# One-hots of a counting sort written one pick at a time, contiguous, in batches of 8 with four buffers

### Which function is being tuned?

```python
probs = softmax(flat @ router_w.T)
topk_probs, topk_idx = top_k(probs, 2)
topk_probs = topk_probs / (sum(topk_probs) + 1e-9)
gates = einsum('nk,nke->ne', topk_probs, one_hot(topk_idx, 8))
h = silu(einsum('nc,ehc->neh', flat, w1)) * einsum('nc,ehc->neh', flat, w3)
out = einsum('ne,nec->nc', gates, einsum('neh,ech->nec', h, w2))
```

### What was edited?

The one-hots of one pick column are written by two instructions, with the slot part, and for the weights also the code, as per-partition scalars read from SBUF in fp32. Weights and moving operand become contiguous. A batch has 8 pick columns, and there are four buffers in place of two. The comparison and the multiplication by the code are one instruction, and the semaphore between them is gone; so is GpSimd's expanded count (L413). In the loop each column's scalar address is computed from the loop's register.

```diff
 GH = H // LN_GROUPS
 UNROLL = 3
 ROUNDS = NT // UNROLL
-HK_BATCH = 16
+HK_BATCH = 8
+HK_BUFS = 4
 HK = H * K
-HK_ROUNDS = HK // HK_BATCH // 2
+HK_ROUNDS = HK // HK_BATCH // HK_BUFS
 FLOAT_BIAS, FLOAT_MANTISSA = 127, 23
 EPS_CONV, EPS_FFN, EPS_GATE = 1e-6, 1e-5, 1e-9
-assert NT % UNROLL == 0 and HK % HK_BATCH == 0 and TILE == BANK and TAIL <= TP
+assert NT % UNROLL == 0 and HK % (HK_BATCH * HK_BUFS) == 0 and TILE == BANK and TAIL <= TP
 
 
 def metaformer_kernel(nc, x, Wa, ba, Wb, bb, Wg, bg, Wo, bo, router_w, w1, w2, w3, out):
@@ -127,10 +128,8 @@
         route_mem = xt
         x1_bf = a_mat[:, :, :].rearrange("p h c -> p (h c)").bitcast(BF16)
         ln2_bf = g_mat[:, :, :].rearrange("p h c -> p (h c)").bitcast(BF16)
-        count_up = x1_bf[:, 0:HK_BATCH * NHI]
-        place = x1_bf[:, HK_BATCH * NHI:HK_BATCH * (NHI + 2 * P)].rearrange(
-            "p (i l n) -> p i l n", i=2, n=HK_BATCH)
-        block_of = ln2_bf[:, 0:2 * HK_BATCH * NHI].rearrange("p (i s n) -> p i s n", i=2, n=HK_BATCH)
+        place = x1_bf[:, 0:HK_BUFS * HK_BATCH * P].rearrange("p (i n l) -> p i n l", i=HK_BUFS, n=HK_BATCH)
+        block_of = ln2_bf[:, 0:HK_BUFS * HK_BATCH * NHI].rearrange("p (i n s) -> p i n s", i=HK_BUFS, n=HK_BATCH)
 
         h_mem = a_mat[:, :, :].rearrange("p h c -> p (h c)")
         h_buf = [h_mem[:, c * TILE:(c + 1) * TILE] for c in range(CH)]
@@ -157,15 +156,16 @@
         iota_bf = sb("iota_bf", [P, NHI], BF16)
         pick_no = sb("pick_no", [P, NHI])
         power_i = sb("power_i", [P, H], I32)
-        code = sb("code", [P, H, K], BF16)
+        code = sb("code", [P, H, K])
         part_i = sb("part_i", [P, 1], I32)
         lane = sb("lane", [P, 1])
         rank_e = sb("rank_e", [P, E])
+        slot_parts = sb("slot_parts", [P, 2, HK])
         exp_n = sb("exp_n", [P, 4, E])
         j512 = sb("j512", [P, N // TILE])
 
-        lo_bf = squared[:, 0:HK // 2].bitcast(BF16)
-        hi_bf = squared[:, HK // 2:HK].bitcast(BF16)
+        lo_f = slot_parts[:, 0, :]
+        hi_f = slot_parts[:, 1, :]
         more = squared[:, HK:HK + E * (N // TILE)].rearrange("p (e j) -> p e j", e=E)
         sorted_f = squared[:, 512:512 + NHI]
         sorted_p = squared[:, 768:768 + NHI]
@@ -219,8 +219,6 @@
         s_rowst = sem("rows_stored")
         s_x1st = sem("x1_stored")
         s_x1bk = sem("x1_loaded_back")
-        s_cu = sem("count_up_ready")
-        s_one = sem("places_marked")
         s_oh = sem("onehots_ready")
         s_inv = sem("sorted_products")
         s_idx = sem("indices_ready")
@@ -408,10 +406,6 @@
                 g.tensor_tensor(group(rows, gr)[:, :, 0:C], group(ln2, gr),
                                 deviation[:, gr * GH:(gr + 1) * GH].unsqueeze(2).to_broadcast([P, GH, C]),
                                 ALU.mult).then_inc(s_rx, 1)
-
-            pool.wait_ge(s_x1st, 16)
-            g.tensor_copy(count_up.rearrange("p (s n) -> p s n", n=HK_BATCH),
-                          iota_bf[:, :].unsqueeze(2).to_broadcast([P, NHI, HK_BATCH])).then_inc(s_cu, 1)
 
 
 
@@ -705,32 +699,28 @@
                 link(v.reduce_sum(slot_f[:, :, k], rest, axis=AX_X))
             link(v.tensor_copy(slot_i, slot_f.rearrange("p h k -> p (h k)")))
             link(v.tensor_scalar(part_of, slot_i, P - 1, None, ALU.bitwise_and))
-            link(v.tensor_copy(lo_bf, part_of))
+            link(v.tensor_copy(lo_f, part_of))
             link(v.tensor_scalar(part_of, slot_i, P.bit_length() - 1, None, ALU.logical_shift_right))
-            link(v.tensor_copy(hi_bf, part_of))
-
-
-            def spread(ap, n):
-                return ap.unsqueeze(1).to_broadcast([P, n, HK_BATCH])
+            link(v.tensor_copy(hi_f, part_of))
+
 
             codes = code[:, :, :].rearrange("p h k -> p (h k)")
-            count = count_up.rearrange("p (s n) -> p s n", n=HK_BATCH)
 
             def onehots(r, i, first):
                 if not first:
-                    dve.wait_ge(s_inv, r * 2 + i - 1)
-                now = bass.ds(r * 2 * HK_BATCH + i * HK_BATCH, HK_BATCH)
-                v.tensor_tensor(place[:, i, :, :], count[:, 0:P, :], spread(lo_bf[:, now], P), ALU.is_equal).then_inc(s_one, 1)
-                v.tensor_tensor(block_of[:, i, :, :], count, spread(hi_bf[:, now], NHI), ALU.is_equal)
-                dve.wait_ge(s_one, r * 2 + i + 1)
-                v.tensor_tensor(place[:, i, :, :], place[:, i, :, :], spread(codes[:, now], P), ALU.mult).then_inc(s_oh, 1)
-
-            dve.wait_ge(s_cu, 1)
+                    dve.wait_ge(s_inv, (r - 1) * HK_BUFS + i + 1)
+                for u in range(HK_BATCH):
+                    n = bass.ds((r * HK_BUFS + i) * HK_BATCH + u, 1)
+                    v.tensor_scalar(place[:, i, u, :], iota_bf[:, 0:P], lo_f[:, n], codes[:, n], ALU.is_equal, ALU.mult)
+                    ins = v.tensor_scalar(block_of[:, i, u, :], iota_bf[:, :], hi_f[:, n], None, ALU.is_equal)
+                ins.then_inc(s_oh, 1)
+
+            dve.wait_ge(s_x1st, 16)
             dve.wait_ge(s_ry, LN_GROUPS)
-            for i in range(2):
+            for i in range(HK_BUFS):
                 onehots(0, i, True)
             with dve.Fori(1, HK_ROUNDS) as r:
-                for i in range(2):
+                for i in range(HK_BUFS):
                     onehots(r, i, False)
 
             tile_more = rest.rearrange("p h e -> p (h e)")[:, 0:NT * E].rearrange("p (t e) -> p t e", e=E)
@@ -992,18 +982,18 @@
             t_.matmul(ps[:, 3, :], ones[:, :], picks, start=True, stop=True).then_inc(s_cnt, 1)
 
             def sort(r, i, first, last):
-                pe.wait_ge(s_oh, r * 2 + i + 1)
+                pe.wait_ge(s_oh, r * HK_BUFS + i + 1)
                 for u in range(HK_BATCH):
-                    ins = t_.matmul(ps[:, 4, 0:NHI], place[:, i, :, u], block_of[:, i, :, u],
-                                    start=first and i + u == 0, stop=last and i * HK_BATCH + u == 2 * HK_BATCH - 1)
+                    ins = t_.matmul(ps[:, 4, 0:NHI], place[:, i, u, :], block_of[:, i, u, :],
+                                    start=first and i + u == 0, stop=last and i == HK_BUFS - 1 and u == HK_BATCH - 1)
                 ins.then_inc(s_inv, 1)
 
-            for i in range(2):
+            for i in range(HK_BUFS):
                 sort(0, i, True, False)
             with pe.Fori(1, HK_ROUNDS - 1) as r:
-                for i in range(2):
+                for i in range(HK_BUFS):
                     sort(r, i, False, False)
-            for i in range(2):
+            for i in range(HK_BUFS):
                 sort(HK_ROUNDS - 1, i, False, True)
```

### What does the profiler show before the change?

The page is one execution under the profiler, slowest core; times in us unless marked ns, Lnnn a source line. Parts: engine busy times, 40 slices in busy tenths (PEclk is TensorE's granted clock), DMA queues, the critical chain, the costliest instruction groups (busy, mean ns, idle before and its releaser), DMA issues.

```text
span 622.2 us, 8730 instructions
## 1 busy us (share of the span) xinstructions
PE 496.4 (80%) x2646; PEld 230.0 (37%) x2646; DVE 371.3 (60%) x599; ACT 210.3 (34%) x345; POOL 332.9 (54%) x348
## 2 busy tenths in 40 slices
PE   1489998406973999999898899898899799979804
PEld 1347868303531333333333233333333233323303
DVE  4842377798861666666565566566566565655516
ACT  1753205700000444444344344343434343434301
POOL 7000013700007577777777777777777777777430
PEclk9879896555555999999999999999999999999955
DMA  8520003042025332332423232323233332343048
GB/s 191 117 52 1 25 24 136 22 179 107 0 93 206 77 114 84 111 120 73 122 75 118 76 118 77 118 81 112 77 117 103 91 99 94 106 89 75 13 165 252
DMA packets 39043, 60.82 MB, mean 98 GB/s; under 512 B 20464, under 2 KB 25584, under 8 KB 38640
## 3 DMA queue, kind: packets, MB, share of 16 engines
q1 hardware_dynamic: 28784, 44.45, 21.0%
q0 software_dynamic: 10240, 16.13, 11.3%
HBM read 23.78 MB, written 13.76 MB: 60 GB/s over the span
## 4 chain that ended last, share of the span: by engine, by line
PE 38%; POOL 25%; DVE 14%; issue 12%; DMA 9%; ACT 2%; SPq 0%; POOLq 0%; DVEq 0%; ACTq 0%
POOL loop_mem L421 14%; PE ps L1030 11%; POOL y_rows_of_picks L427 11%; PE ps L1044 6%; PE ps L997 6%; DMA loop_mem<-token_rows,gather_idx 6%; PE ps L929 2%; PE ps L952 2%; PE ps L1015 2%; PE ps L917 1%; PE ps L969 1%; PE ps L918 1%; DMA arena<-x_dram 1%; DMA g_mat<-y_rows_of_picks 1%; DVE x_tile L770 1%
## 5 line engine op out<-in xcount | busy, mean ns | idle before, releaser
L519 ACT ACTIVATE loop_mem<-ps 128x512 f32<-128x512 f32 x195 | 116.5, 597 | 287.0 <-PE ps L1030 287.0
L421 POOL DMA_INDIRECT loop_mem<-token_rows,gather_idx x156 | 150.6, 966 | 113.6 <-DVE scatter_idx L765 63.5
L791 DVE TENSOR_TENSOR a_mat<-loop_mem,ps 128x512 f32<-128x512 f32 x195 | 134.1, 688 | 129.2 <-ACT loop_mem L519 124.9
L1030 PE MATMUL ps<-x_tile,w_ring 64*128 64x512 f32 x780 | 203.8, 624 | 0.9 <-DVE x_tile L770 0.8
L427 POOL DMA_INDIRECT y_rows_of_picks<-loop_mem,scatter_idx x156 | 152.3, 976 | 57.7 <-issue 45.1
L1044 PE MATMUL ps<-a_mat,w_ring 128*64 128x512 f32 x390 | 126.0, 617 | 1.0 <-DVE h_tail L785 1.0
L1030 PEld LDWEIGHTS ps<-x_tile,w_ring 64*128 64x128 f32 x780 | 68.4, 188 | 102.3 <-DVE a_mat L791 50.4
L1015 PE MATMUL ps<-ident,loop_mem 128*128 128x128 f32 x156 | 25.9, 289 | 41.5 <-DMA loop_mem<-token_rows,gather_idx 41.5
L402 POOL TENSOR_TENSOR g_mat<-a_mat,stat 128x1024 f32<-128x1024 f32 x4 | 7.6, 1900 | 85.0 <-DVE stat L634 85.0
L997 PE MATMUL ps<-g_mat,a_mat 128*128 128x156 bf16 x128 | 37.1, 470 | 14.1 <-DVE a_mat L726 14.1
L1044 PEld LDWEIGHTS ps<-a_mat,w_ring 128*64 128x64 f32 x390 | 23.2, 134 | 67.3 <-issue 43.1
(11 more groups left out here) (160 smaller groups left out, 448.2 us busy)
## 6 DMA issues: line engine op xcount, KB each, us to landing
w_ring<-w_all SPq DMA_DIRECT2D x39, 384.0 KB, 2.7
w_ring<-w_all SPq DMA_DIRECT2D x39, 192.0 KB, 3.3
token_rows<-arena SPq DMA_DIRECT2D x1, 4352.0 KB, 11.7
loop_mem<-L_ffn_w_dram SPq DMA_DIRECT2D x16, 160.0 KB
loop_mem<-token_rows,gather_idx POOLq DMA_INDIRECT x156
y_rows_of_picks<-loop_mem,scatter_idx POOLq DMA_INDIRECT x156, 2.2
arena<-x_dram SPq DMA_DIRECT2D x4, 512.0 KB, 8.3
x_rows<-a_mat SPq DMA_DIRECT2D x1, 2048.0 KB, 6.9
```

Of the source, the lines that this page charges most:

```text
L421: g.indirect_dma_start(x_rows[j][:, q, :], None, rows_dram, bass.IndirectOffsetOnAxis(ap=gather_idx[:, t, q:q + 1], axis=0)).then_inc(m_x[ ...
L519: a.activation(silu_buf[c % 2], ps[:, 2 * (c % 2), :], ACT.Silu).then_inc(m_s, 1)
L791: v.tensor_tensor(h_buf[c], silu_buf[c % 2], ps[:, 2 * (c % 2) + 1, :], ALU.mult).then_inc(m_hd, 1)
L1030: ins = t_.matmul(ps[:, bank, :], w13_ring[j][k, c * P:(c + 1) * P], x_tile[j][k, :], start=True, stop=True)
```

### How fast was the old version?

| what | us |
|---|---|
| time, median of 3 (lowest to highest) | 624.3 (624.22 to 624.73) |
| the profiled execution's own time | 623.92 |
| its span | 622.2 |
| VectorE from the first one-hot to the decoding's first instruction (141.76 to 182.73 of the span) | 40.97 |
| TensorE busy in 145.5 to 182.7 (128 matmuls) | 37.15 |
| VectorE busy in the same stretch | 28.19 |
| granted TensorE clock in that stretch | 0.50 |

### What was expected?

VectorE was to bound the sort: 128 pairs at 0.34 us take 43.5 us, the tile table adds 2.4 us, so decoding starts at 187.7 instead of 182.73, 5 us later. Forecast 629 us, range 617 to 644.

### Did it help?

Slower: a run takes 2.0% more time than it did.

The kernel takes 637.47 us after the change (median of four runs, 635.89 to 637.70) against 624.51 before: ratio 1.0202, 95% interval 1.0185 to 1.022, 13 us slower, about 2%. The profiled execution took 635.89 us, its span is 634.1 us, 11.9 us over the span before. The other three runs have spans of 635.7 to 635.9; the 1.6 us between them and the profiled one isn't explained here.

The account below looks back on a forecast made before the run.

Parts of the forecast that it names:

- slow register addresses: In the one-hots: register addresses hold up each VectorE instruction; a pair at 0.45 us makes the kernel 643 us.
- The main cause: In the sort: TensorE speeds up and VectorE becomes the bound, with 24 long instructions turned into 256 short ones.
- the price of the place instruction: In the one-hots on VectorE: each short instruction, place or block, costs 0.17 us, 0.34 us a pair.
- The exposed tile table: Behind the last one-hot on VectorE: the tile table, hidden behind TensorE before, adds 2.4 us.
- The loop behind it, which is unchanged, moves with it: Behind the decoding: the unchanged loop shifts by as much as the decoding does, 5 us later.
- GpSimd's expanded count, which goes away, was not on the path: In the sort: dropping GpSimd's expanded count changes nothing on the path; one-hots still begin at 141.76.

### Why the prediction had the direction right and the size wrong

The prediction forecast 629 us and the kernel took 637.5: slower, as forecast, but by 13.0 us where 4.5 were forecast. The time lies inside the stated range of 617 to 644, but that is luck: the upper end was there for slow register addresses (643 us), which the runs do not show.

**The main cause, and it was foreseen in kind.** The sort went from TensorE's pace to VectorE's. Before, 128 matmuls at 0.29 us set it, while VectorE needed only 0.23 us for each pick column: it wrote 16 columns with three long instructions, and the first two such groups start 3.65 us apart (141.76 to 145.41).

```profile
145.41 1.22 DVE L723 TENSOR_TENSOR a_mat<-a_mat,y_both 128x2048 bf16<-128x2048 bf16 x1
```

After, TensorE needs 0.15 us, but VectorE's 256 short instructions take 50.35 us, 0.393 for each column, and between its batches TensorE waits 28.9 us for them in all. With only the block one-hots (the moving operand) written by one long instruction for a batch of 8 columns again, a batch cost 2.50 us against 3.15 and the kernel took 628.25 us, although each matmul was then as slow as before.

**The step that failed: the price of the place instruction.** This is the short instruction that writes the weights of one pick column, 128 columns with two per-partition scalars (slot part and code); the block instruction writes the moving operand, 156 columns with one scalar. The prediction put both at 0.17 us, 0.34 for a pair and 43.5 us for all. The block instruction does cost 0.17. The place instruction costs 0.224: a distance of 0.15 us, read from an instruction with one scalar on 64 columns, was carried over to 128 columns and two scalars, in the expectation that bf16 columns would pay for most of the difference. Eight forms of the short instruction, each run eight times back to back, showed the parts: 0.068 us fixed, 0.061 us for each scalar operand, 0.27 ns for each bf16 column, nothing for the second operation. So 0.054 us on each of 128 place instructions, 6.9 us, were missing. With a second scalar given to the block instruction too, the one-hots took 58.1 us and the kernel 643.95. Of the 0.39 us of a pair 0.18 are scalars: the largest part.

The rows before the change had nearly this price: a per-partition scalar lengthened an instruction of 156 columns from 0.24 to 0.30 us. Had the place instruction's second scalar been charged those 0.06 us, a pair would have come to 0.40 us, 128 pairs to 51.2 in place of 43.5, and the forecast to about 637 us.

The Trainium skill, "VectorE: DVE Perf Modes", section on the TRN2 errata, gives 58 cycles at 0.96 GHz plus the columns over the mode's factor; with four columns a cycle, an estimate from that page is 0.10 us for 156 columns. As a distance of starts the form with constants, 0.110 us, agrees nearly (one such instruction lasts 0.198); scalars come on top, 0.06 us each here.

**Register addresses.** The prediction feared that they hold up each instruction (643 us at 0.45 us a pair). They cost nothing visible: a pair takes 0.39 us with constant addresses and with addresses from the loop's register.

**The exposed tile table** was sized rightly. The table of the tiles' experts, hidden behind TensorE before, takes 2.34 us behind the last one-hot (190.09 to 192.43), where 2.4 were forecast.

**"The loop behind it, which is unchanged, moves with it"** missed 2.2 us. The tile table also releases the expert weights' loads, and the 2 MB load of the residual rows is queued behind them. Before, the first of these was issued 6.5 us ahead of the loop's first gather (180.20 against 186.72) and the 2 MB load 0.6 us ahead of it (186.12). After, the first came only 3.4 us ahead (193.05 against 196.41) and the 2 MB load 2.6 us behind the gather's issue (198.96), and the gather took 10.9 us against 8.7. With the table computed ahead of the one-hots it took 6.6 us and the kernel 633.6.

**"GpSimd's expanded count, which goes away, was not on the path"** was false, by 2.0 us the other way. It ran while VectorE computed the routing, and an instruction with two inputs in SBUF took 2.63 us under it in place of 0.69; all of VectorE's chain up to the one-hots came later. With the copy put back, unused, these 2.63 us came back and the one-hots started at 141.56 in place of 139.74. The Trainium skill, "SBUF — State Buffer", section "Who interferes with whom", says that a VectorE instruction with two SBUF inputs and a GpSimd instruction that reads SBUF exclude each other; the traces agree: 0.69, 1.59 and 2.63 us with no copy, half of it and all of it.

These two misses cancel by chance (+2.2 and -2.0 us); what is left of the difference in the span, 11.9 against 5.0 forecast, is the 6.9 us of the place instruction. The median of four runs lies another 1.6 us above the profiled run, which no trace here explains.

### What carries over to other kernels?

Price a short VectorE instruction by its parts and by the distance of starts, not by its duration: a fixed part, a part for each per-partition scalar, and the columns. At 128 bf16 columns the columns are the smallest part (0.035 of 0.22 us), so one long instruction with a broadcast operand won over eight short ones with scalars (0.72 us against 8 x 0.17 for the block one-hots of 8 columns), although it goes at half the columns a second (0.58 ns a column against 0.27). When the pace moves from one engine to another, look for what the old bound was hiding: here a table, and behind it loads that had been done in time.

### What did the runs show of the hardware?

- A contiguous moving operand halves a matmul's time here: 0.15 us for 156 bf16 columns against 0.29 with a step of 16 elements, at a granted clock of 0.50 (the 1.2 GHz level) in both. At the same clock, with contiguous weights and a moving operand of step 8 it was 0.30 us, so it is the moving operand, not the weights. The Trainium skill, "SBUF — State Buffer", section "Door 1: The DMA port swizzle", says that consecutive accesses to the same 16-byte line run at full bandwidth and that each access that crosses to a new line pays. A line holds eight bf16, so at steps of 8 and of 16 every access is to a new line; that both cost nearly the same agrees. The same passage gives eight bf16 as how far one can stride for free; at a step of exactly eight that does not hold here.
- A second arithmetic operation in one VectorE instruction was free (156 bf16 columns: 0.110 us from start to start with one and with two), a second per-partition scalar was not (0.172 to 0.232 us).
